# Attention split into a projection run and a pair run, the experts' second product turned with two accumulators, and the scan reordered

## The diff under test

Attention becomes two stages. The first projects all batches, normalises q and k head by head, and stores q, k and v in DRAM in pieces of 128 columns. The second loads one pair at a time and runs all 64 pairs in one sequence; sums of exponentials are collected for four pairs on different rows of one tile, inverted once, and spread by a product; spreading and the output product of a batch fall into the pairs of the next. The experts' second product is computed turned, with weights as the stationary operand and its two 64-row halves in turn; the bias is added on VectorE and the result is turned back. Even and odd experts add into two DRAM tensors, which the next stage sums as it loads x. The weight ring has twelve places, six gathers are out at a time, and indices are read in place. In the scan, steps of TensorE and VectorE change places. The diff, cut: the body of attention that goes is seen in the kernel above.

```diff
+        self.other = other
+        if other is not None:
+            self.more = s.sb("more", [P, unroll, GT, D])
+            self.x_added = s.sem("x_added")
...
+        rows = bass.ds(group * SEQ, SEQ)
+        if self.other is not None:
+            if not (isinstance(i, int) and i == 0):
+                wait_at(sp, self.x_added, self.unroll * i + (u + 1 - self.unroll), ready)
+            sp.dma_start(self.more[:, u], self.other[rows, :].rearrange("(t p) d -> p t d", p=P)
+                         ).then_inc(self.x_landed[u], 16)
...
+        if self.other is not None:
+            dve.tensor_tensor(x, x, self.more[:, u], ALU.add).then_inc(self.x_added, 1)
+            wait_at(dve, self.x_added, n1, ready)
...
-EU = 4
+EU = 12
+GATHERS = 6
+YS = 4
...
-                    if load:
-                        sp.wait_ge(acc_set, 16)
+                    sp.dma_start(b2[:], b2_dram).then_inc(b1_landed, 16)
+                    sp.wait_ge(zero_set, 1)
+                    sp.dma_start(acc2_dram.rearrange("(a p) d -> p a d", p=P),
+                                 zero[:].unsqueeze(1).to_broadcast([P, TOKENS // P, D])).then_inc(acc_set, 16)
+                    sp.wait_ge(acc_set, 32 if load else 16)
...
+                def gather(e):
+                    pool.indirect_dma_start(xg[:, e % GATHERS, :], None, xn_dram, bass.IndirectOffsetOnAxis(index[:, e:e + 1], 0)
+                                            ).then_inc(gathered[e % GATHERS], 16)
+                for e in range(GATHERS):
+                    gather(e)
+                pool.sem_inc(y_free, YS)
+                for e in range(EXPERTS):
+                    if e + GATHERS < EXPERTS:
+                        pool.wait_ge(gathered[e % GATHERS], 16 * (e // GATHERS) + 16)
+                        pool.wait_ge(gT_psum, e + 1)
+                        gather(e + GATHERS)
+                    pool.wait_ge(y_ready, e + 3)
+                    if e > 1:
+                        pool.wait_ge(scattered[e % 2], 16 * (e // 2))
+                        pool.sem_inc(y_free, 1)
+                    pool.indirect_dma_start((acc_dram, acc2_dram)[e % 2], bass.IndirectOffsetOnAxis(index[:, e:e + 1], 0),
+                                            y[:, e % YS, :], None, compute_op=ALU.add).then_inc(scattered[e % 2], 16)
+                for k in range(2):
+                    pool.wait_ge(scattered[k], 16 * (EXPERTS // 2))
             @block.tensor
...
+                def outer(i, u):
+                    v = u % 2
+                    wait_at(pe, h_ready, count(i, u), ready)
+                    wait_at(pe, yT_ready, count(i, u), ready)
+                    for a in range(YC):
+                        for c in range(HID // P):
+                            for half in range(2):
+                                j = (2 * a + half) * (HID // P) + c
+                                last = pe.matmul(pYT[YK * half:YK * half + YK, a * P:(a + 1) * P], w2[:, u, j, :], h[:, v, j, :],
+                                                 start=(c == 0), stop=(c == HID // P - 1))
+                    last.then_inc(yT_psum, 1)
+                def turn_back(i, u):
+                    v = u % 2
+                    wait_at(pe, yT_ready, count(i, u, 2), ready)
+                    wait_at(pe, y_ready, count(i, u), ready)
+                    for a in range(YC):
+                        last = pe.transpose(pY[:, v, a * P:(a + 1) * P], yT[:, v, a, :], const.ident[:])
+                    last.then_inc(y_psum, 1)
                 def step(i, u, more):
-                    v = u % 2
-                    if more > 0:
-                        hidden(*later(i, u, 1))
+                    outer(i, u)
                     if more > 1:
-                        turn(*later(i, u, 2))
-                    wait_at(pe, h_ready, count(i, u), ready)
...
-                    pe.matmul(pY[:, v, 0:D], const.ones[0:1, :], b2[:, u, :], start=True, stop=False,
-                              skip_group_check=True)
-                    for j in range(HC):
...
+                def outer_biased(i, u):
+                    wait_at(dve, yT_psum, count(i, u, 2), ready)
+                    dve.sem_inc(w_free, 1)
+                    bias = b2[:, bass.ds(EU * i + u, 1), :].rearrange("p e a -> p (e a)").unsqueeze(2).to_broadcast([P, YC, P])
+                    dve.tensor_tensor(yT[:, u % 2], pYT[:, 0:D].rearrange("p (a n) -> p a n", a=YC), bias, ALU.add
+                                      ).then_inc(yT_ready, 1)
...
-                    if more > 0:
-                        biased(*later(i, u, 1))
+                    outer_biased(i, u)
+                    if more > 1:
+                        biased(*later(i, u, 2))
                     wait_at(dve, y_free, count(i, u), ready)
                     wait_at(dve, y_psum, count(i, u), ready)
-                    dve.sem_inc(w_free, 1)
-                    dve.tensor_scalar(y[:, u, :], pY[:, u % 2, 0:D], keep_vals[:, bass.ds(EU * i + u, 1)], None, ALU.mult
+                    dve.tensor_scalar(y[:, u % YS, :], pY[:, u % 2, 0:D], keep_vals[:, bass.ds(EU * i + u, 1)], None, ALU.mult
                                       ).then_inc(y_ready, 1)
...
+def project_heads(nc, const, x_all, x_dram, other_dram, qkv_dram, wqkv_dram, nw_dram):
...
+            def _(sp):
+                def load(i, u):
+                    norm.load(sp, ready, x_dram, i, u, 2 * i + u)
+                def group(i, u, coming):
+                    n = 2 * i + u
+                    for t in range(GT):
+                        k = GT * n + t
+                        if t == 0 and not (isinstance(i, int) and i == last_i):
+                            load(i + 1, u)
+                        for a in range(3):
+                            if a < 2:
+                                wait_at(sp, unit_ready, 2 * k + (a + 1), ready)
+                            else:
+                                wait_at(sp, chunk_kept, CHUNKS * k + 2 * CHUNKS, ready)
+                            sp.dma_start(qkv_dram[bass.ds(n, 1), :, t * P:(t + 1) * P, a, :].rearrange("n q p d -> p (n q) d"),
+                                         qkv[:, t, a].rearrange("p (q h) d -> p q (h d)", q=PAIRS)).then_inc(stored[t], 16)
+                load(0, 0)
+                sp.dma_start(w_raw, wqkv_dram).then_inc(w_landed, 16)
+                sp.dma_start(nw[:], nw_dram).then_inc(w_landed, 16)
+                load(0, 1)
...
+                def group(i, u, coming):
+                    n = 2 * i + u
+                    for t in range(GT):
+                        k = GT * n + t
+                        squares(k, t, 0)
+                        if t:
+                            unit(k - 1, t - 1, 1)
+                        if coming and t == 0:
+                            moments(*coming)
+                        squares(k, t, 1)
+                        unit(k, t, 0)
+                        if coming and t == 1:
+                            normalise(*coming)
+                        if coming and t == 2:
+                            lower(*coming)
+                    unit(GT * n + GT - 1, GT - 1, 1)
...
+            def _(act):
+                def keep(k, t, j):
+                    wait_at(act, chunk_psum, CHUNKS * k + (j + 1), ready)
+                    heads = slice((j % 2) * QW // DH, (j % 2 + 1) * QW // DH)
+                    act.activation(qkv[:, t, j // 2, heads, :], pc[:, j, :].rearrange("p (h d) -> p h d", d=DH),
+                                   ACT.Copy).then_inc(chunk_kept, 1)
+                def squares(k, t, a):
+                    wait_at(act, chunk_kept, CHUNKS * k + (CHUNKS + 2 * a + 2), ready)
+                    wait_at(act, summed, 2 * k + (a + 1), ready)
+                    act.activation(sq[:, a], qkv[:, t, a], ACT.Square).then_inc(sq_ready, 1)
+                def group(i, u, coming):
+                    n = 2 * i + u
+                    for t in range(GT):
+                        k = GT * n + t
+                        wait_at(act, stored[t], 48 * n + 16, ready)
+                        for a in range(2):
+                            keep(k, t, 2 * a)
+                            keep(k, t, 2 * a + 1)
+                            squares(k, t, a)
+                        keep(k, t, 4)
+                        keep(k, t, 5)
+                        if coming and t == 2:
...
+                def group(i, u, coming):
+                    n = 2 * i + u
+                    norm.kept(pe, ready, i, u)
+                    wait_at(pe, lowered, n + 2, ready)
+                    for t in range(GT):
+                        k = GT * n + t
+                        tokens = slice(t * P, (t + 1) * P)
+                        if coming and t == 3:
+                            turn(*coming)
+                        for j in range(CHUNKS):
+                            columns = slice(j * QW, (j + 1) * QW)
+                            wait_at(pe, chunk_kept, CHUNKS * k + (j + 1), ready)
```

(93 more changed lines are left out.)

## What the kernel has to compute

```python
x = x + 0.5 * ffn0(layernorm(x))     # experts
x = x + attn0(layernorm(x))          # 8 batches of 512 tokens, 16 heads of 64
x = x + 0.5 * ffn0(layernorm(x))     # experts again
x = x + 0.5 * ffn1(layernorm(x))     # r * (relu(k)^2 @ Wv), mixed with the token before
x = x + attn1(layernorm(x))          # state-space scan, 4 x 1024 tokens, 16 heads of 32, state 64
x = x + 0.5 * ffn1(layernorm(x))

def ffn0(x):                         # 48 experts, each takes its 128 best tokens
    vals, idx = top_k((xf @ Wr.T).T, cap)
    w = softmax(vals, axis=-1)
    h = gelu(einsum('ecd,esdm->ecsm', xf[idx], W1) + b1[:, None])   # s=4 slots, m=256
    y = einsum('ecsm,esmk->ecsk', h, W2) + b2[:, None]              # k=64 columns a slot
    return zeros.at[idx.reshape(-1)].add((y.reshape(E, cap, D) * w[..., None]).reshape(-1, D))

def attn0(x):
    x = rmsnorm(x)
    q, (k, v) = x @ Wq, split(x @ Wkv)                              # heads of 64
    q, k = head_rmsnorm(q), head_rmsnorm(k)
    sim = tanh(einsum('bhid,bhjd->bhij', q, k) / 50) * 50 * 64 ** -0.5
    return einsum('bhij,bhjd->bhid', softmax(sim), v) @ Wo
```

## The kernel as it stood

| what | value |
|---|---|
| median of 3 runs | 2928.09 us (2926.48 to 2928.87) |
| profiled execution, its own time | 2929.37 us |
| span of its profile | 2927.4 us |
| mean granted clock of TensorE | 0.896 |
| busy: PE / DVE / ACT / POOL | 2362.6 / 1687.8 / 1199.7 / 1188.4 us |
| experts a: routing, then experts | 0 to about 160 us, then to about 470 us |
| attention | about 475 to about 1600 us |
| experts b: routing, then experts | to about 1720 us, then to about 2040 us |
| first token mixer | about 2050 to 2175 us |
| scan stage: projections, decay sums, scan | to about 2335, 2420 and 2795 us |
| second token mixer | to the end |

### Profiler output for the unedited kernel

The page is one execution under the profiler, slowest core; times in us unless marked ns, Lnnn a source line. Parts: engine busy times, 40 slices in busy tenths (PEclk is TensorE's granted clock), DMA queues, the critical chain, the costliest instruction groups (busy, mean ns, idle before and its releaser), DMA issues. The chain is left out here.

```text
span 2927.4 us, 51497 instructions
## 1 busy us (share of the span) xinstructions
PE 2362.6 (81%) x15372; PEld 1668.7 (57%) x15372; DVE 1687.8 (58%) x2205; ACT 1199.7 (41%) x1402; POOL 1188.4 (41%) x899
## 2 busy tenths in 40 slices
PE   3089995998989889999997249998679917888868
PEld 1089994555546464646464149997455505555646
DVE  5922222667676767585767852222665595555557
ACT  1022222756575748466574112221224415454522
POOL 2034442656666657575665014443011023333300
PEclk8589996999999999999998669999889957888889
DMA  5257774000000000000000317775201101000001
GB/s 168 79 168 248 243 250 154 15 8 0 8 0 8 0 8 0 8 0 8 0 8 23 118 53 250 243 249 166 68 23 55 57 0 37 21 21 21 22 19 50
DMA packets 96381, 210.69 MB, mean 72 GB/s; under 512 B 9536, under 2 KB 63264, under 8 KB 83616
## 3 DMA queue, kind: packets, MB, share of 16 engines
q1 hardware_dynamic: 77856, 184.48, 18.0%
q0 software_dynamic: 18432, 25.18, 4.4%
HBM read 171.88 MB, written 41.94 MB: 73 GB/s over the span
## 5 line engine op out<-in xcount | busy, mean ns | idle before, releaser
L906 POOL TENSOR_TENSOR attn_total<-attn_total,attn_pr 128x1024 f32<-128x1024 f32 x128 | 317.1, 2477 | 29.1 <-ACT attn_pr L936 12.5
L931 ACT ACTIVATE attn_pr<-attn_pS 128x1024 f32<-128x1024 f32 x256 | 248.3, 1020 | 134.8 <-PE attn_pS L1003 134.6
L1013 PE MATMUL attn_pO<-attn_pr,attn_va 128*64 128x512 f32 x1024 | 258.0, 624 | 41.8 <-DVE attn_qk L831 40.9
L836 DVE RECIPROCAL attn_qk<-attn_pN 128x512 f32<-128x512 f32 x64 | 214.8, 3357 | 105.9 <-PE attn_pN L1022 105.9
L912 POOL TENSOR_TENSOR attn_rn<-attn_ss,const_minus_half 128x16 f32<-128x16 f32 x64 | 190.3, 2989 | 164.4 <-DVE attn_ss L804 163.9
L936 ACT ACTIVATE attn_pr<-attn_pr 128x2048 f32<-128x2048 f32 x128 | 245.2, 1915 | 10.8
L902 POOL TENSOR_TENSOR attn_total<-attn_pr 128x1024 f32<-128x1024 f32 x64 | 153.2, 2393 | 141.7 <-PE attn_pN L1022 99.5
L620 PE MATMUL moe_a_pH<-moe_a_xgT,moe_a_w 128*128 128x128 f32 x1536 | 184.9, 279 | 1.3 <-ACT moe_a_xgT L651 0.8
L620 PE MATMUL moe_b_pH<-moe_b_xgT,moe_b_w 128*128 128x128 f32 x1536 | 184.7, 279 | 1.3 <-ACT moe_b_xgT L651 0.8
L620 PEld LDWEIGHTS moe_a_pH<-moe_a_xgT,moe_a_w 128*128 128x128 f32 x1536 | 178.3, 195 | 1.9 <-issue 1.9
L620 PEld LDWEIGHTS moe_b_pH<-moe_b_xgT,moe_b_w 128*128 128x128 f32 x1536 | 178.1, 194 | 1.9 <-issue 1.9
(11 more groups left out here) (407 smaller groups left out, 5379.6 us busy)
## 6 DMA issues: line engine op xcount, KB each, us to landing
moe_a_w<-in_w SPq DMA_DIRECT2D x48, 1024.0 KB
moe_b_w<-in_w SPq DMA_DIRECT2D x48, 1024.0 KB
moe_a_w<-in_w SPq DMA_DIRECT2D x48, 256.0 KB
moe_b_w<-in_w SPq DMA_DIRECT2D x48, 256.0 KB
all_x<-x SPq DMA_DIRECT2D x16, 512.0 KB, 3.9
gz<-mamba_proj_gz SPq DMA_DIRECT2D x32, 256.0 KB, 2.0
mamba_scan_zg<-gz SPq DMA_DIRECT2D x16, 512.0 KB, 3.5
all_x<-in_x SPq DMA_DIRECT2D x8, 512.0 KB, 4.4
```

Of the source, the lines that this page charges most:

```text
L836: dve.reciprocal(rec, pN[:].rearrange("p (t n) -> p t n", t=GT)).then_inc(rec_ready, 1)
L906: pool.tensor_tensor(total[:], total[:], pr[:, b, :, j, :], ALU.add).then_inc(added, 1)
L931: act.activation(pr[:, p % 2, :, j, :], pS[:, j % 2], ACT.Tanh).then_inc(tanh_ready, 1)
L1013: last = pe.matmul(pO[DH * v:DH * v + DH, :], va[:, j, 2 * p + v, :], pr[:, p % 2, v, j, :], start=(j == 0), stop=(j == GT - 1))
```

## Measured

New time over old: 0.9314, so faster.

The changed kernel takes 2726.65 us (median of 4 runs, 2723.75 to 2730.01) against 2927.57 us, a ratio of 0.9314 with a 95% interval of 0.9298 to 0.933: 201 us less. The profiled execution spans 2722.4 us, 205.0 us less than the one before. The stages stand behind barriers, so their borders can be compared. The table takes each stage from the first statistics of x on VectorE in it to those in the next. The forecast's 5 us for the second accumulator, which two stages read, stand at the first token mixer.

What follows compares the result with a forecast made beforehand. The prediction took TensorE to bound both expert stages. Its terms, -85 (experts), -73 (attention), -12 (scan) and +5 us (second accumulator), summed to -165 us: 2763 us, range 2660 to 2860, faster 0.93.

Steps and rivals of the forecast that it cites:

- the second accumulator: Extra additions and loads where the next stages sum the experts' two DRAM tensors: a cost of 5 us in all.
- Experts: Both expert stages, bound by TensorE: cheaper second product, bias matmuls swapped for transposes; 5.4 us an expert, 85 us gained.
- Weights: Expert stages: weights must stream near 290 GB/s; twelve buffers filled ahead should cover it.
- The stores of 512 bytes: Attention's projection: 0.04 us a packet, so 98,304 packets on 16 engines need 245 us; 290 us taken for the projection.
- The forecast's rival: Attention's projection: 512-byte stores take 0.1 us each, making it 614 us and the kernel about 3087 us; slower given 0.05.
- Attention: Attention split into projection and pairs: 1027 us in all against 1100 us, a gain of 73 us.
- the third term: Attention's sum: 25 us for the second start and the tail, beside 290 us for projection and 712 us for pairs.
- Scan: Scan's project product waits 36.7 us for the gate; the new order of steps may give back 12 us.

## Looking back

### Why the total was right and three of its terms were not

**The main cause.** The kernel became 201 us faster through two things in the main. The two expert stages lost 55 us each: the second product, with 64 columns held and its column halves in turn, takes 44 us less of TensorE's time a stage, and the bias matmuls, less what turns the result back, 15 us. The scan lost 76 us, because the new order of its steps closed TensorE's waits for VectorE (36.7 us in all, then 1.2 us), and TensorE's clock then stayed up. Attention, the largest part of the diff, gave 25 us. The forecast of -165 us had the direction and a size within a fifth, but its terms missed by +25, -48 and +64 us and partly cancelled. So that the total came as close as it did was in part luck.

**Experts: mechanism right, gain undersized (85 us forecast, 110 us measured).** The forecast said that TensorE is the limit there, that the second product falls from 1.95 to 1.05 us an expert as its two 64-column halves overlap, and that two bias matmuls and two new transposes cancel. The product went from 96.7 / 48 = 2.01 us to 52.5 / 48 = 1.09 us, as said. The bias was mis-sized: I had priced its two matmuls at the mean of all matmuls, 0.12 us, but they stream 256 columns, and the group takes 33.3 us for 96, 0.35 us each, in the kernel before (count | busy us, mean ns | idle):

```profile
L633 PE MATMUL moe_a_pY<-moe_a_b,const_ones 1*128 1x256 f32 x96 | 33.3, 426 | 0.0
```

So 0.69 us went and 0.39 us (18.5 / 48) came. The sum is 2.01 + 0.69 - 1.09 - 0.39 = 1.22 us an expert, 59 us a stage. With the halves run one after the other the kernel took 2767.84 us, 41 us more, and each expert stage 23 us more: so much of a stage's gain comes from the turn of the halves. The other 21 us of the product and the 15 us of the bias are read from the groups and were not tried one by one. TensorE is busy 307.2 of 308 us of the experts before and 250.3 of 251 us after, which rules out that the second accumulator or the deeper gathers made the gain by themselves; whether they were needed to hold the new pace was not tried.

The Trainium skill, "TensorEngine Tiling (Array Packing)", section "When to Use Tiling", says that where the streamed operand has at most 64 columns, the two operands are to be exchanged and two column tiles used; "Theoretical Speedup" gives up to 2x for it. The trace agrees: 96.7 / 52.5 = 1.84.

**Weights: right.** The forecast said that twelve places for experts' weights, filled ahead, would cover a stream near 290 GB/s. It ran at 285 to 311 GB/s with a DMA share of 0.96 to 1.02 while loads were out, and TensorE stayed busy. The ring had room: weights landed in a median of 6.1 and 8.8 us, 19.8 us at most, and the last of a stage were asked for 51 us before their first use. Whether fewer places would do was not tried.

**The stores of 512 bytes: right.** The forecast's rival, by which the kernel would end slower, had them at 0.1 us a packet and attention's projection run at 614 us. Over the whole kernel the added packets of all sizes cost 0.042 us each in the mean. With v stored a second time, a third more stores, the kernel took 2729.45 us for 2726.65 us and the projection run 292.8 us for 292.7 us. The Trainium skill, "DMA: Bandwidth & Descriptors", section "Specifications", puts the smallest transfer for line rate at 512 bytes. No run here shows the full rate of such pieces: with v stored twice 234 GB/s, mostly of them, flowed at a DMA share of 0.82, where the loads of weights ahead of the experts made 412 GB/s at 1.02 in one window.

**Attention: gain oversized (73 us forecast, 25 us measured), by its fixed costs.** The forecast gave 290 us to the projection, 712 us to the pairs and 25 us to the second start and the tail, and set their sum against 1100 us, which measured 1111 us. The chunks took 293 us and the pairs 702 us, from the first score to the last value product, so the steady parts were right to 3 and 10 us. What failed is the third term. From the end of the chunks to the first score 28 us pass, for the last norms, the barrier, the first load and the weights. From the last value product to the next stage 44 us pass, and ahead of the first chunk there are 18 us that the sum had left out. Together that is 90 us where the sum had 25. The old stage had 22 us ahead of its first chunk and 21 us behind its last value product, so the split added 47 us at the ends. The two new ends as windows of the changed kernel (start:end and length in us; busy us of PE, its weight loads, DVE, ACT and POOL, with counts; clock, DMA share, GB/s):

```profile
741.00:768.00 27.00, 1.97 (x8) 1.57 (x8) 5.54 (x11) 0.06 (x1) 4.05 (x5) 0.54 0.72 243
1471.00:1512.00 41.00, 30.43 (x94) 16.83 (x92) 9.86 (x12) 0.00 (x0) 3.17 (x2) 0.79 0.00 1
```

In the first TensorE works 2 of 27 us. In the second it takes turns with VectorE on one tile, and nothing of a next batch is left to fill the gaps (start, duration, engine and line, count, idle before it):

```profile
1477.12 3.36 DVE L1077 RECIPROCAL attn_rec<-attn_px 128x512 f32<-128x512 f32 x1 [2.05 <-PE attn_px L1209]
...
1480.63 1.99 PE L1213 MATMUL attn_px<-attn_rec,attn_spread 128*128 128x512 f32 x2 [3.57 <-DVEq L1079]
...
1482.65 0.69 DVE L1082 TENSOR_TENSOR attn_o<-attn_raw,attn_px 128x512 f32<-128x512 f32 x1 [2.17 <-PE attn_px L1213]
...
1491.95 6.57 PE L1217 MATMUL attn_px<-attn_wo,attn_o 128*128 128x256 f32 x16 [0.78 <-DVE attn_o L1082]
...
1499.04 3.72 PE L1217 MATMUL attn_px<-attn_wo,attn_o 128*128 128x256 f32 x16 [0.51 <-DVE all_x L1085]
```

The low clock costs here too: it is granted at 0.53 from 1480 to 1491 us and at 0.50 from 1492 to 1497 us, and at 1.00 from 1499 us on. The 16 matmuls of an output product take 6.57 us in the first token group and 3.72 us in the next, and a spread takes 1.99 to 2.08 us behind the wait for the reciprocals and 1.13 us at 1471 us.

The gain was also paid for in TensorE work. Attention had 994 us of it in 1116 us and has 1010 us in 1090 us: idle fell from 122 to 80 us, but the totals, 70.6 us in the kernel before, became sums and spreads of 30.8 + 75.3 = 106.1 us.

```profile
L1022 PE MATMUL attn_pN<-attn_total,const_ones 128*64 128x512 f32 x256 | 70.6, 621 | 7.6 <-POOL attn_total L906 7.6
```

VectorE fell from 762 to 532 us, mostly by 48 reciprocals of 3.36 us less. That alone could not shorten a stage in which TensorE was busy 89% of the time.

**Scan: the step that failed most (12 us forecast, 76 us measured).** The forecast saw a wait of 36.7 us for the gate and expected a third of it back. It had no term for the clock and so took the matmuls' own time as fixed. In the kernel before, TensorE waits for the gate's product in 24 of 32 chunks, mostly for 1.55 us, and what it runs next is slow. Two chunks of its timeline, one with the wait and one without:

```profile
2611.05 3.75 PE L1900 MATMUL mamba_scan_p_so<-mamba_scan_wout,mamba_scan_yT 128*128 128x256 f32 x8 [1.55 <-DVE mamba_scan_yT L1976]
2614.73 1.94 PE L1869 MATMUL mamba_scan_p_y<-mamba_scan_mat,mamba_scan_xw 128*32 128x128 f32 x32
...
2622.88 1.97 PE L1900 MATMUL mamba_scan_p_so<-mamba_scan_wout,mamba_scan_yT 128*128 128x256 f32 x8
2624.78 1.08 PE L1869 MATMUL mamba_scan_p_y<-mamba_scan_mat,mamba_scan_xw 128*32 128x128 f32 x32
```

The same matmuls take 3.75 and 1.94 us behind a wait, and 1.97 and 1.08 us behind none: 2.6 us lost for 1.55 us of waiting. The granted clock over the scan was 0.85 of 2.4 GHz before, so a part of it ran at 1.2 GHz, and 0.98 after. By the windows of the scan, TensorE's busy time for the same 3,550 matmuls fell from 305.8 to 264.3 us, 41 us by the clock, and its idle from 53 to 18 us, 35 us by the waits. The slow matmuls also lengthen the next wait, since the decays that feed the gate came behind the 1.94 us of products within the chunk.

The cause was tried directly. With the old order of steps put back on TensorE and on VectorE the kernel took 2805.16 us and the scan 361 us. With both put back, and seven matmuls a chunk that nobody reads placed just ahead of TensorE's wait, it took 2777.61 us and the scan 329 us at a granted clock of 1.00: about 50 us of added work, and 32 us less time for the scan. With only one order put back, TensorE's or VectorE's, the kernel took 2723.51 and 2724.33 us, no more than with both new (2726.65 us), and the waits for the gate were 2.2 and 2.0 us in all. The gain is a threshold, not a sum: either order closes the wait, the clock then stays up, and the other order adds nothing. In the changed kernel the gate's product is there 1.6 us before TensorE asks for it.

The Trainium skill, "TensorE: Matmul & The Clock Gate", section "A second HAM failure mode: psum-queue depth-cycling", tells of a kernel whose short idles between groups of matmuls made the clock go back and forth between its two levels. By that rule the scan should speed up beyond its waits once they close, and the trace agrees: 41 us of its 76 us.

**The second accumulator: a small cost, as forecast, but undersized.** Summing it was put at 5 us in all. The first token mixer alone became 8.9 us longer, with eight additions of 1.22 us on VectorE, which is busy 85.7 of 116 us there without them. The routing ahead of the experts was not delayed by the larger prefetch: the first gather starts at 152.5 us, and started at 152.7 us.

### What to carry to other kernels

A short wait of TensorE in each turn of a loop is to be priced with the matmuls behind it: if the mean length of the same matmul differs between turns with and without the wait, closing the wait pays more than the wait (here 76 us for 36.7 us). Such a gain can be a threshold: here either of two reorderings closed the wait and gave all of it. A stage split in two has a second start, and what used to overlap at its end may drain alone. These ends are to be read from the trace before the steady part is called a gain (here 28 us between the two runs, and 44 us at the end where 21 us had been).

### What the hardware showed unexpectedly

- In the old scan TensorE ran 305.8 of 359 us, with waits of mostly 1.55 us in 24 of 32 chunks and of 0.39 us in nearly all, and the granted clock was 0.85. With the longer wait filled, and the 0.39 us waits left, it was granted 1.00.
- Adding 403 matmuls to the window of the scan raised TensorE's busy time only from 307.6 to 309.4 us, as the clock rose from 0.84 to 1.00.
- The experts' second product, 16 matmuls of the trace an expert with 64 columns held and 128 streamed, took 0.068 us each with the two column halves in turn, 0.099 us with eight of one half and then eight of the other, and 0.126 us in the shape before (128 columns held, 64 streamed).
